# Fewer semaphore waits on TensorE in an expert loop, and VectorE's copies and combines in turn

**Profile.** The page is one execution under the profiler, slowest core; times in us unless marked ns, Lnnn a source line. Parts: engine busy times, 40 slices in busy tenths (PEclk is TensorE's granted clock), DMA queues, the critical chain, the costliest instruction groups (busy, mean ns, idle before and its releaser), DMA issues.

```text
span 396.1 us, 8794 instructions
## 1 busy us (share of the span) xinstructions
PE 310.3 (78%) x2109; PEld 267.7 (68%) x2117; DVE 226.1 (57%) x962; ACT 214.0 (54%) x670; POOL 226.0 (57%) x249
## 2 busy tenths in 40 slices
PE   7296887898785951210399999999999999999990
PEld 4165765776664851110299999999999999898990
DVE  4225979798788598679224444444545445445540
ACT  4245486675565340000187777777777777644540
POOL 5710320257766747878677207777777777733441
PEclk9759689879876568555579999999999999999997
DMA  7951203062110111111122101122111111110000
GB/s 209 309 129 38 70 0 108 10 179 83 38 51 31 43 38 44 50 57 44 43 60 59 31 1 51 51 59 59 54 56 57 58 53 51 55 36 28 29 28 20
DMA packets 26708, 24.46 MB, mean 62 GB/s; under 512 B 3987, under 2 KB 23587, under 8 KB 26662
## 3 DMA queue, kind: packets, MB, share of 16 engines
q0 software_dynamic: 6144, 13.32, 10.6%
q1 hardware_dynamic: 20518, 10.58, 10.1%
HBM read 15.14 MB, written 8.75 MB: 60 GB/s over the span
## 4 chain that ended last, share of the span: by engine, by line
PE 55%; POOL 20%; DVE 11%; issue 8%; DMA 2%; ACT 2%; POOLq 0%; DVEq 0%; ACTq 0%
PE at_ps L1255 22%; PE wh_ps L1236 19%; POOL sorted_rows L360 13%; POOL rstd L369 4%; PE at_ps L1253 3%; PE wh_ps L1119 2%; PE q_ps L1227 2%; DVE rows L640 2%; DVE bn L660 1%; DVE bn L668 1%; ACT wh L441 1%; DVE lrelu L613 1%; PE q_ps L1107 1%; PE q_ps L1146 1%; DMA xnT<-in_x 1%
## 5 line engine op out<-in xcount | busy, mean ns | idle before, releaser
L1055 DVE SCALAR_TENSOR_TENSOR rows<-at_ps,rows 128x128 f32 x155 | 54.4, 351 | 106.2 <-PE at_ps L1255 52.3
L547 ACT ACTIVATE hid<-wh_ps,unit_w 128x128 f32<-128x128 f32 x310 | 88.7, 368 | 39.0 <-PE wh_ps L1236 38.9
L1255 PE MATMUL at_ps<-experts,hid 128*128 x620 | 102.6, 298 | 0.0
L396 POOL DMA_INDIRECT out_x<-rows x64 | 62.5, 977 | 54.6 <-DVE rows L1055 44.6
L1236 PE MATMUL wh_ps<-xnT,unit_w 128*128 x620 | 89.3, 288 | 0.9 <-ACT xnT L561 0.9
L1255 PEld LDWEIGHTS at_ps<-experts,hid 128*128 128x128 f32 x620 | 81.2, 190 | 7.4 <-issue 0.6
L360 POOL DMA_INDIRECT sorted_rows<-rows,pos x64 | 66.2, 1035 | 34.5 <-issue 17.3
L1236 PEld LDWEIGHTS wh_ps<-xnT,unit_w 128*128 128x128 f32 x620 | 76.9, 194 | 4.9 <-issue 1.7
L390 POOL DMA_INDIRECT rows<-sorted_rows,row_of x64 | 61.5, 962 | 20.8 <-issue 18.0
L556 ACT ACTIVATE xn<-rows 128x128 f32<-128x128 f32 x64 | 31.0, 484 | 26.5 <-DMA rows<-sorted_rows,row_of 26.4
L1042 DVE COPY unit_w<-experts 128x258 f32 x155 | 41.4, 310 | 1.8 <-issue 1.8
(11 more groups left out here) (189 smaller groups left out, 400.5 us busy)
## 6 DMA issues: line engine op xcount, KB each, us to landing
xnT<-in_x SPq DMA_DIRECT2D x8, 512.0 KB, 4.5
adj_sb<-in_adj SPq DMA_DIRECT2D x8, 512.0 KB, 5.1
experts<-in_L_ffn_W SPq DMA_DIRECT2D x1, 1024.0 KB, 6.6
experts<-in_L_ffn_W SPq DMA_DIRECT2D x2, 512.0 KB, 8.2
sorted_rows<-rows,pos POOLq DMA_INDIRECT x64, 2.4
rows<-sorted_rows,row_of POOLq DMA_INDIRECT x64, 2.5
out_x<-rows POOLq DMA_INDIRECT x64
w_raw<-in_L_gnn_W SPq DMA_DIRECT2D x1, 64.0 KB, 3.2
```

Source lines behind the costliest of these rows:

```text
L396: nc.gpsimd.indirect_dma_start(out=out_v, out_offset=bass.IndirectOffsetOnAxis(ap=rows[:, q + 1, TOK:TOK + 1].bitcast(I32), axis=0), in_=r ...
L547: last = nc.scalar.activation(hid[:, n % HR, c, :], of_unit(wh_ps, n, HC * P)[:, c * P:(c + 1) * P], ACT.Gelu, bias=unit_w[:, n % WR, B1 + ...
L1055: nc.vector.scalar_tensor_tensor(out=o, in0=of_unit(at_ps, n, P), scalar=rows_flat[:, bass.ds(at + e + CW, 1)], in1=o, op0=ALU.mult, op1=A ...
L1255: last = nc.tensor.matmul(of_unit(at_ps, n, P), hid[:, n % HR, c, :], experts[:, bass.ds(e, 1), W2C + c * P:W2C + (c + 1) * P], start=Fals ...
```

**Starting point.**

| quantity | value |
|---|---|
| time, median of 3 runs | 399.11 us (396.64 to 402.25) |
| the profiled execution's own time | 398.02 us |
| its span in the profile | 396.1 us |
| TensorE matmul busy (PE) | 310.3 us, 78% |
| TensorE weight loads busy (PEld) | 267.7 us, 68% |
| VectorE busy (DVE) | 226.1 us, 57% |
| ScalarE busy (ACT) | 214.0 us, 54% |
| GpSimd busy (POOL) | 226.0 us, 57% |
| share of the chain that ended last: L1255, L1236 | 22%, 19% |

**Computes.**

```python
def gnn(h, adj, W, a):                    # h is the layer norm of x
    Wh = h @ W
    e = leaky_relu((Wh @ a1)[:, :, None] + (Wh @ a2)[:, None, :], 0.2)
    attn = softmax(where(adj > 0, e, -9e15), axis=2)
    return attn @ Wh

def ffn(xf, gate_w, gate_b, W1, b1, W2, b2):   # xf is the layer norm of x + gnn
    probs = softmax(xf @ gate_w + gate_b)
    top2_vals, top2_idx = top_k(probs, 2)
    cw = zeros((N, 8)).at[arange(N)[:, None], top2_idx].add(top2_vals)
    for w1, bb1, w2, bb2, we in experts:       # 128 -> 256 -> 128, float32
        acc += we[:, None] * (gelu(xf @ w1 + bb1) @ w2 + bb2)

x = x + gnn(layernorm(x), adj, W, a)
x = x + ffn(layernorm(x), ...)
```

**Patch.** On TensorE, twelve waits per pair become three in the steady part of the loop: `turn` waits for its normalised tile, the even `up` for the weight copies of both its units, the even `down` for the GELUs of both. On VectorE, two copies followed by two combines become copy, combine, copy, combine, and the ring of weight buffers has seven places in place of eight.

```diff
@@ -33,7 +33,7 @@
 B2C = W2C + HC * P
 WCOLS = B2C + P
 XR = 24
-WR = 8
+WR = 7
 HR = 4
 XN = 4
 ABSENT = -1000.0
@@ -1061,16 +1061,12 @@
             words = [load_word(j) for j in range(AHEAD // 2 + 1)]
             for n in range(AHEAD):
                 copy_weights(n, expert_in(words[n // 2], n % 2))
-            for j in range((NU + 1) // 2):
-                n = 2 * j
-                for k in range(2):
-                    if n + k + AHEAD < NU:
-                        copy_weights(n + k + AHEAD, expert_in(words[j + AHEAD // 2], k))
-                if n + 2 + AHEAD < NU:
-                    words.append(load_word(j + 1 + AHEAD // 2))
-                for k in range(2):
-                    if n + k < NU:
-                        combine(n + k, words[j])
+            for n in range(NU):
+                if n + AHEAD < NU:
+                    copy_weights(n + AHEAD, expert_in(words[(n + AHEAD) // 2], n % 2))
+                if n % 2 == 0 and n + 2 + AHEAD < NU:
+                    words.append(load_word((n + 2 + AHEAD) // 2))
+                combine(n, words[n // 2])
 
         @block.tensor
         def _(pe):
@@ -1221,17 +1217,20 @@
             xnT_flat = xnT[:, :, :].rearrange("n t w -> n (t w)")
 
             def turn(q):
+
                 pe.wait_ge(xn_ready, q + 1)
-                if q >= 2:
+                if 2 <= q < 5:
                     pe.wait_ge(xnT_ready, q - 1)
                 nc.tensor.transpose(q_ps[:, (q % 2) * 512:(q % 2) * 512 + P], xn[:, q % XN, :], ident[:, :]).then_inc(xnT_done, 1)
 
             def up(n, word):
                 at = tile_times(word, n % 2, P)
-                pe.wait_ge(weights_ready, n + 1)
-                pe.wait_ge(xnT_ready, min(n // 2 + 1, NT))
-                if n >= 6:
-                    pe.wait_ge(hid_ready, pair_end(n - 6))
+
+
+                if n % 2 == 0:
+                    pe.wait_ge(weights_ready, pair_end(n))
+                    if n < 6 or n // 2 + 2 >= NT:
+                        pe.wait_ge(xnT_ready, min(n // 2 + 1, NT))
                 for c in range(HC):
                     last = nc.tensor.matmul(of_unit(wh_ps, n, HC * P)[:, c * P:(c + 1) * P], unit_w[:, n % WR, c * P:(c + 1) * P],
                                             xnT_flat[:, bass.ds(at, P)], start=True, stop=True)
@@ -1243,11 +1242,13 @@
 
             def down(n, word):
                 e = expert_in(word, n % 2)
-                pe.wait_ge(hid_ready, n + 1)
+
+                if n % 2 == 0:
+                    pe.wait_ge(hid_ready, pair_end(n))
                 if n == 0:
                     pe.wait_ge(b2_step, 6)
                     pe.wait_ge(experts_loaded, 48)
-                if n >= 6:
+                if n >= 6 and n % 2 == 0 and n + 2 >= NU:
                     pe.wait_ge(o_added, pair_end(n - 6))
                 b2_rows = experts_bf[0:65, bass.ds(e, 1), 2 * B2C + 1:2 * WCOLS:2]
                 nc.tensor.matmul(of_unit(at_ps, n, P), ones_bf[0:65, 0:P], b2_rows, start=True, stop=False)
```

**Estimate beforehand.** The prediction took TensorE's matmuls as the limit. It took about seven eighths of 8.3 us of idle time at dropped waits, 7 us, so 399.1 - 7 gives 392 us, with 8 chances in 10 between 382 and 400.

**After the run.** New time over old: 0.9445, so faster.

| quantity | before | after |
|---|---|---|
| time, median of 4 runs | 398.1 us (396.64 to 402.25) | 376.7 us (374.91 to 378.29) |
| ratio, with 95% interval | | 0.9445 [0.9358, 0.9533] |

What follows compares the result with a forecast made beforehand.

Steps and rivals of the forecast that it cites:

- the limit on TensorE: From 220 to 380 us, TensorE's matmuls cover all the time at granted clock 1.00; VectorE is off the path.
- the alternation of VectorE's copies and combines: On VectorE, a copy fills the 0.48 us a combine waits for the one before; only slack, no gain by itself.
- dropped waits as the source of the gain: On TensorE, idle time before weight loads where waits are dropped: 8.3 us over 77.5 pairs, about 7 us taken.
- would wait for the second: Even unit needs both weight copies; TensorE late by 0.1 us a pair costs 7.8 us, ending at 407; doubted.
- 0.107 us a pair: Idle before first layer's loads (2.9 us) and bias rows (3.3 us), 6.2 us over 58 pairs, where waits are dropped.
- the gaps in front of the second layer's other loads: 6.0 us of idle time between 240 and 380 us, with no wait taken out directly in front; not counted.
- register work that stays: On TensorE, register arithmetic and the load of the pair's word make up the rest of the gaps and stay.
- all three gaps: Idle before second layer's loads, first layer's loads and bias rows together: 16.3 us over the 77.5 pairs.
- the two places that the prediction charged: In front of the first layer's loads and the bias rows, where waits are dropped: 8.3 us over 77.5 pairs.

**Why the kernel gained three times what was forecast.**

**The main cause.** Before the change TensorE's array did not set the pace of the expert loop; TensorE's own instruction stream did. The engine's sequencer has to work through a pair's matmul instructions, the load of the pair's word into a register, the arithmetic on it and the standalone waits, and that took 2.42 us a pair (mean of 55 pairs) where the same pairs take 2.11 us in the changed kernel. The change takes five standalone waits a pair out of the stream, each worth about 0.105 us, so that the stream needs about 2.42 - 5 x 0.105 = 1.90 us (an estimate) and the matmuls set the pace again. Of the 0.52 us that leave the stream the kernel gains 0.32 us, down to the matmuls' own pace. From the first unit to the last, the bias rows' loads start 182.9 us apart before (202.5 to 385.3 us) and 160.1 us apart after (205.0 to 365.1 us), 22.8 us less; the span shrank by 20.1 us, and the loop began 2.5 us later in the profiled execution after.

What shows it, each against a rival:

- It is TensorE's waits. With these alone changed the kernel took 378.68 us; with VectorE's new order and the ring of seven alone it took 400.07 us, against 398.1 us before.
- It is not that semaphores came late. With five waits a pair put back into the changed kernel, all for semaphores met before the loop, the time was 399.76 us.
- The cost is a threshold, not a price per wait. Two such waits a pair left 377.33 us, five gave 399.76 us and nine 429.8 us. The pair took 2.11, 2.42 and 2.84 us: flat while the stream fits beside the matmuls, and 0.1045 us a wait between five and nine.
- A wait costs nothing where the stream has room. The kernel before with all its waits, but with constants for tile and expert on TensorE, took 378.54 us and 2.11 us a pair.

**Where the prediction was right.** It put the limit on TensorE and said that the alternation of VectorE's copies and combines earns nothing by itself; VectorE's part alone took 400.07 us. It named dropped waits as the source of the gain, and feared only mildly that TensorE, which now asks for both weight copies of a pair at once, would wait for the second. The changed kernel shows no such wait: its first-layer loads stand idle for 0.0 us of 140. In the trace with TensorE's waits alone changed such waits do appear, in the last fifteen pairs, which took 32.1 us in place of 30.1 us; so the alternation may be worth about 2 us once the waits are out, which the medians (378.68 and 376.7 us) do not settle.

**The step that failed: which gaps the waits were charged with.** The prediction read TensorE's full busy time as the array's own pace and charged the waits only with the weight loads' idle time directly behind a dropped wait, 0.107 us a pair; the gaps in front of the second layer's other loads it left to register work that stays. But these instructions pass through one stream in order, and when it is late, places and waits do not match one to one. From start to start, over the eleventh to the sixtieth pair, a pair lost 0.17 us in front of the bias rows' loads, 0.10 us between the transpose and the first layer, and 0.06 us behind the bias rows, where no wait was dropped; it lost nothing in front of the transpose and between the two first layers, where two of the five standalone waits stood. Once the stream fits, nearly all the gaps close, whatever stood in front of them; the 6.0 us before the second layer's loads fell to 1.6 us in equal stretches. The register work did stay, and stopped costing anything.

These are records from the trace before, TensorE's sequencer instructions, which the views of the profile leave out, and its weight loads (start in us, record's length in ns; the matmul records are not listed):

```
272.918    51  EVENT_SEMAPHORE  L1234   (two waits)
273.011   141  LDWEIGHTS        L1227
273.023    32  ALU_OP           L1236   (carries the third wait)
273.116    89  FUSED_REGOPS     L1236
273.254   187  LDWEIGHTS        L1236
273.283    51  EVENT_SEMAPHORE  L1234
273.363   190  LDWEIGHTS        L1236
273.389    32  ALU_OP           L1236
```

The first-layer weight load at 273.254 follows the end of the address arithmetic (273.116 + 0.089 us) by 0.05 us: the array is fed as fast as addresses are ready. In the changed kernel the same arithmetic ends at 273.502 us and its load starts at 274.090 us: there the stream is 0.59 us ahead of the array. A wait's record is 51 ns long, but from its start to the next sequencer instruction 105 to 106 ns pass here (272.918 to 273.023, 273.283 to 273.389), close to the 0.1045 us by which the period grew with each wait from five to nine a pair. "Perfetto Trace Analysis" in the Trainium skill (Sequencer-only Instruction) says that only the execution of such an instruction is recorded, and neither its fetch and decode nor its push; the 51 ns recorded of about 105 ns agree.

**The second step: the size of the gaps.** Idle time before weight loads added up to 0.21 us a pair, and the prediction's largest sum, 16.3 us with all three gaps, was built on that. The true loss was 2.424 - 2.108 = 0.316 us a pair. A load's record lasts 0.19 us while loads follow each other every 0.11 us when the array is fed, so a record covers part of the gap behind it. In the kernel before, the bias row's load starts at 274.236 us, 0.205 us after the start of the load ahead of it (274.031 us), and the records leave only 0.013 us idle between the two; in the kernel after, the same step takes 0.111 us (272.751 to 272.862 us). The loss has to be read from start to start. This step weighed more than the first: at the two places that the prediction charged, the loss from start to start was 0.268 us a pair in place of 0.107, and 0.268 x 77.5 = 20.8 us would have come near the 21.4 us measured.

**What could have been read beforehand.** The weight loads at the start of the kernel before's loop, from the timeline from 192 to 212 us:

```profile
204.91 0.10 PEld L1253 LDWEIGHTS at_ps<-experts,ones_bf 65*128 65x128 bf16 x1
...
207.03 0.10 PEld L1253 LDWEIGHTS at_ps<-experts,ones_bf 65*128 65x128 bf16 x1
...
209.15 0.10 PEld L1253 LDWEIGHTS at_ps<-experts,ones_bf 65*128 65x128 bf16 x1
...
211.27 0.10 PEld L1253 LDWEIGHTS at_ps<-experts,ones_bf 65*128 65x128 bf16 x1
```

Three pairs in a row take 2.12 us, with ten of the twelve waits (three or four standalone in place of five). Just before, from 190 to 200 us, the granted clock was 0.50, its lower level of 1.2 GHz, with TensorE busy 2.55 us of the 10, and a first layer's eight loads took 1.78 us (from 198.89 us) in place of 0.97 us. The stream ran ahead of such a slow array, and then the lead was used up: in the sequencer's records the address arithmetic of a pair's first first-layer load ended 0.77, 0.65, 0.55, 0.27 and 0.05 us before that load (loads at 204.02, 206.14, 208.26, 210.38 and 212.53 us). Later, at a granted clock of 1.00 (2.4 GHz), the same code runs at 2.40 us a pair (271.84 to 274.24 us). A loop that starts faster than it goes on, at the same matmuls, showed the floor, 2.12 us, and hinted that something ahead of the array falls behind; the two missing waits would have been the other reading. The floor gives (2.42 - 2.12) x 75 pairs = 22.5 us, against the 21.4 us measured.

**What to carry to other kernels.**

On an engine with short instructions and register-computed addresses, add up the instruction stream per iteration, waits and register operations included, and compare it with the work of the array; in this loop what exceeded it was lost in every iteration, and what lay below it was free. Removing a few stream instructions can therefore bring nothing, their full price, or, as here, only the part down to the threshold (0.32 of 0.52 us a pair), so find out first on which side of the threshold the loop is: compare its period early on, when the stream is ahead, with its steady period, from start to start. Short gaps spread over several lines, here only in part named "issue", can belong to one late stream; add them together, from start to start, before charging them to the instruction in front of each.

**What was not expected of the hardware.**

- A standalone wait for a semaphore that has long been met takes TensorE's sequencer about 0.105 us (0.1045 us by the period from five to nine a pair, 0.106 us from start to start in the records), twice its recorded 51 ns.
- A weight load of 128x128 float32 shows 0.19 us in the records, while in a fed array loads start every 0.11 us; idle time read between such records was too small by a third here (0.21 against 0.32 us a pair).
- A loop that the stream limits can still show PE as 100% busy: 20.00 of 20 us with 158 matmuls, as with 182 where the array sets the pace.
